# A weight quantizer's second pass moved from VectorE and GpSimd to VectorE and ScalarE

### Which function is being tuned?

```python
def weight_quant(w):
    scale = 1.0 / jnp.clip(jnp.mean(jnp.abs(w)), 1e-05)
    return jnp.clip(jnp.round(w * scale), -1, 1) / scale
...
# w1: (4096, 1024), w2: (1024, 4096), float32
x = x + attn_a(layernorm(x))     # 16 heads of 64, causal
x = x + ffn(layernorm(x))        # bit_linear(w1), conv of 3 taps, silu, bit_linear(w2)
x = x + attn_b(layernorm(x))     # differential attention, 8 head pairs, no mask
x = x + ffn(layernorm(x))        # the same w1 and w2
```

### What does the change do?

A unit of the second pass now goes one of two ways. Either VectorE scales it and adds MAGIC (which rounds it), and ScalarE writes the sign of the result less MAGIC as fp8; or VectorE does it alone in three operations. The planner takes the second way when a rounded unit still waits for ScalarE. GpSimd has no part in it. There are six buffers in place of four (the four of AXIN, and two tiles that are free at that time), each with a semaphore of its own; the first units may begin 1 us after the scale by the planner's clock, in place of 14, and a load waits for the fp8 result of six units before. Signs are put into ScalarE's order ahead of the exp of a step, and are part of the planner's model.

```diff
+WRING = 6
+NSIGN = 1
...
+def unit_buf(g, u):
+
+    k = u % WRING
+    return g["AXIN"][:, k * D:(k + 1) * D] if k < 4 else g["OS" if k == 4 else "XBW"][:, 0:D]
...
-                       wabs=1250, wscale=1000, wclip=1500)
+                       wabs=1250, wscale=1000, wround=800, wclip=2400)
...
+                    if work[0] == "wround" and len(signs) >= NSIGN:
+                        work = ("wclip", work[1])
...
+                        if work[0] == "wround":
+                            self.nrnd[work[1]] = len(self.nrnd)
+                            signs.append((start + 950, work[1]))
+                        else:
+                            self.nclp[work[1]] = len(self.nclp)
+                            stored(work[1], start + 2550)
...
-                    units.extend((clock + 14000 + 2600 * k, ("wclip", k)) for k in range(NUNIT))
+                    units.extend((clock + 1000, ("wround", k)) for k in range(WRING))
...
+        def signed(u, p):
+
+            self.act.setdefault(p, []).append(u)
+            self.nsgn[u] = len(self.nsgn)
+            stored(u, act + 150)
+
+        def stored(u, t):
+            self.sp.append((t, "wst", u))
+            if u + WRING < NUNIT:
+                self.sp.append((t + 1, "wld", NUNIT + u + WRING))
+                units.append((t + 8000, ("wround", u + WRING)))
+                units.sort()
...
-                done.append(max(t + 100, done[-1] if done else 0) + 170 + (4 - r) * 208)
+
+                serve(t)
+                while signs and signs[0][0] <= t and act + 200 <= t:
+                    u = signs.pop(0)[1]
+                    act = max(act, t) + 1080
+                    signed(u, p)
+                act = max(t + 100, act) + 170 + (4 - r) * 208
+                done.append(act)
...
+    def sign(u):
+
+        s.wait_ge(S["wround"], P.nrnd[u] + 1)
+        q = P.nst[u]
+        if q >= 4:
+            s.wait_ge(S["wst%d" % (q % 4)], 16 * (q // 4))
+        s.activation(g["WQ8"][:, q % 4 * D:(q % 4 + 1) * D], unit_buf(g, u), AF.Sign,
+                     bias=g["MAG"][:], saturate=False).then_inc(S["wsign"], 1)
+
+    for n in range(P.steps + 1):
+        for u in P.act.get(n, ()):
+            sign(u)
...
-    def ternary(u):
-
-        p_.wait_ge(S["wclip"], u + 1)
-        if u >= 4:
-            p_.wait_ge(S["wst%d" % (u % 4)], 16 * (u // 4))
-        p_.tensor_tensor(g["WQ8"][:, (u % 4) * D:(u % 4 + 1) * D],
-                         g["AXIN"][:, (u % 4) * D:(u % 4 + 1) * D],
-                         free_ap(g["MAG"], 0, [[0, D]]), OP.subtract,
-                         saturate=False).then_inc(S["wter"], 1)
...
+    def wround(u):
+
+        w = unit_buf(g, u)
+        v.wait_ge(S["ldv%d" % (u % WRING)], 16 * (u // WRING + 1))
+        v.tensor_scalar(w, w, g["PERS"][:, u // 32:u // 32 + 1], MAGIC, OP.mult, OP.add
+                        ).then_inc(S["wround"], 1)
+
     def wclip(u):
...
+        w = unit_buf(g, u)
+        v.wait_ge(S["ldv%d" % (u % WRING)], 16 * (u // WRING + 1))
+        v.tensor_scalar(w, w, g["PERS"][:, u // 32:u // 32 + 1], 1.0, OP.mult, OP.min)
+        v.drain()
+        v.tensor_scalar(w, w, -1.0, MAGIC, OP.max, OP.add)
+        q = P.nst[u]
+        if q >= 4:
+            v.wait_ge(S["wst%d" % (q % 4)], 16 * (q // 4))
+        v.drain()
+        v.tensor_scalar(g["WQ8"][:, q % 4 * D:(q % 4 + 1) * D], w, MAGIC, None, OP.subtract,
+                        saturate=False).then_inc(S["wclip"], 1)
...
-                v.memset(g["MAG"][:], MAGIC)
+                v.memset(g["MAG"][:], -MAGIC)
```

More of the change, by code:

```diff
@@ L94, in __init__ @@
         self.dve, self.pool, self.sp = [], [], []
+        self.act = {}
+        self.nrnd, self.nsgn, self.nclp = {}, {}, {}
         self.place()
@@ L98, in __init__ @@
         self.sp.sort()
+        self.nst = {u: k for k, u in enumerate(u for _, kind, u in self.sp if kind == "wst")}
     def step(self, n):
@@ L145, in serve @@
                     ready, work = units.pop(0)
[L147 to L156, removed]
+                    if work[0] == "wround" and len(signs) >= NSIGN:
+                        work = ("wclip", work[1])
+                    if work[0] == "wabs":
+                        n = work[1]
+                        self.sp.append((at.get(n - 4, start - 12000), "wld", n))
+                        at[n] = start + 1300
+                        if n == NUNIT - 1:
+                            wsum = True
+                    else:
+                        if work[1] < WRING:
+                            self.sp.append((start - 12000, "wld", NUNIT + work[1]))
+                        if work[0] == "wround":
+                            self.nrnd[work[1]] = len(self.nrnd)
+                            signs.append((start + 950, work[1]))
+                        else:
+                            self.nclp[work[1]] = len(self.nclp)
+                            stored(work[1], start + 2550)
                 else:
@@ L186, in place @@
         wsum = False
+        signs, act = [], 0
         n_pv = 0
@@ L297, in place @@
         serve(1 << 59)
+        while signs:
+            u = signs.pop(0)[1]
+            act = max(act, t) + 1080
+            signed(u, self.steps)
+            serve(1 << 59)
 def attn_sp(s, g, S, which, src, dst):
@@ L324, in qk, with ternary @@
             wload(bass.AP(wt.tensor, woff + c * 128, [[ww, 128], [128 * ww, DC], [1, 128]]))
-    def uload(n):
-        if n >= NUNIT + 4:
-            s.wait_ge(S["wter"], n - NUNIT - 3)
-        elif n >= NEARLY + 4:
+    def ternary(u):
+        if u in P.nsgn:
+            s.wait_ge(S["wsign"], P.nsgn[u] + 1)
+        else:
+            s.wait_ge(S["wclip"], P.nclp[u] + 1)
+    def uload(n):
+        u = n - NUNIT
+        if u >= 0:
+            if u >= WRING:
+                ternary(u - WRING)
+            elif u == 0:
+                s.wait_ge(S["xn"], TT)
+                s.wait_ge(S["xtr"], TT)
+            s.dma_start(unit_buf(g, u), unit_ap(dr, u)).then_inc(S["ldv%d" % (u % WRING)], 16)
+            return
+        if n >= NEARLY + 4:
             s.wait_ge(S["wabs"], n - NEARLY - 3)
@@ L333, in uload @@
             s.wait_ge(S["wabe"], n - 3)
[L334 to L340, removed]
+        s.dma_start(g["WU"][:, (n % 4) * D:(n % 4 + 1) * D], unit_ap(dr, n)
+                    ).then_inc(S["ldu%d" % (n % 4)], 16)
     for j in range(TT):
@@ L363, in attn_sp @@
         else:
-            s.wait_ge(S["wter"], k + 1)
-            s.dma_start(unit_out_ap(dr, k), g["WQ8"][:, (k % 4) * 1024:(k % 4 + 1) * 1024]
-                        ).then_inc(S["wst%d" % (k % 4)], 16)
+            ternary(k)
+            q = P.nst[k] % 4
+            s.dma_start(unit_out_ap(dr, k), g["WQ8"][:, q * D:(q + 1) * D]
+                        ).then_inc(S["wst%d" % q], 16)
     if P.causal:
-        s.wait_ge(S["wter"], NUNIT)
         for k in range(4):
@@ L600, in attn_act @@
         vev(j)
-    for n in range(P.steps):
+    def sign(u):
[8 more added lines that the diff above has]
+            sign(u)
+        if n == P.steps:
+            break
         c, gr, i, kt, r = P.step(n)
@@ L698, in attn_pool @@
             bias(*w)
-        elif kind == "wter":
-            ternary(*w)
         elif kind == "qk":
@@ L856, in wscale @@
         v.drain()
-    def wclip(u):
[L859 to L863, removed]
-        v.drain()
-        v.tensor_scalar(w, w, -1.0, MAGIC, OP.max, OP.add).then_inc(S["wclip"], 1)
+    def wround(u):
[3 more added lines that the diff above has]
+                        ).then_inc(S["wround"], 1)
+    def wclip(u):
+        w = unit_buf(g, u)
+        v.wait_ge(S["ldv%d" % (u % WRING)], 16 * (u // WRING + 1))
+        v.tensor_scalar(w, w, g["PERS"][:, u // 32:u // 32 + 1], 1.0, OP.mult, OP.min)
+        v.drain()
+        v.tensor_scalar(w, w, -1.0, MAGIC, OP.max, OP.add)
[5 more added lines that the diff above has]
+                        saturate=False).then_inc(S["wclip"], 1)
     def epi(G):
@@ L915, in attn_dve @@
             wabs(*w)
+        elif kind == "wround":
+            wround(*w)
         elif kind == "wclip":
@@ L1330 @@
              "oproj", "oadd", "ldu0", "ldu1", "ldu2", "ldu3", "wabe", "wabs", "wacc", "wsum",
-             "wclip", "wter", "wst0", "wst1", "wst2", "wst3", "lamsum", "lamexp", "lam", "lambc", "ovar", "opow", "ors"]
+             "wround", "wsign", "wclip", "ldv0", "ldv1", "ldv2", "ldv3", "ldv4", "ldv5",
+             "wst0", "wst1", "wst2", "wst3", "lamsum", "lamexp", "lam", "lambc", "ovar", "opow", "ors"]
 FFN_SEMS = ["ldx0", "ldx1", "ldw1_0", "ldw1_1", "ldw1_2", "ldw1_3", "ldw2_0", "ldw2_1",
@@ L1421, in attn_tiles @@
                 sb(st, "WV", DC * D, BF16); sb(st, "WQK", 4 * D, BF16); sb(st, "WST", 2 * D)
-                sb(st, "AXIN", 4 * D); sb(st, "XB", 2 * D, BF16)
+                sb(st, "AXIN", 4 * D)
+                with ExitStack() as wst:
+                    sb(wst, "XBW", D)
+                sb(st, "XB", 2 * D, BF16)
```

### What does the profiler show before the change?

The page is one execution under the profiler, slowest core; times in us unless marked ns, Lnnn a source line. Parts: engine busy times, 40 slices in busy tenths (PEclk is TensorE's granted clock), DMA queues, the critical chain, the costliest instruction groups (busy, mean ns, idle before and its releaser), DMA issues.

```text
span 2854.6 us, 54769 instructions; the slowest of 8 cores (2836.7 to 2854.6 us)
## 1 busy us (share of the span) xinstructions
PE 2267.9 (79%) x17540; PEld 1285.9 (45%) x17540; DVE 1798.9 (63%) x3510; ACT 1585.5 (56%) x2185; POOL 764.8 (27%) x616
## 2 busy tenths in 40 slices
PE   4888776686478888898499999999983678788897
PEld 2434332242345555564244555555541445455553
DVE  3377788832578888887233444544433678888885
ACT  2577544460455555553138999999930655555551
POOL 2222556600012332235223222221100023322432
PEclk9999877788679999999699999999997889999999
DMA  6467455417301001101422000100028001110000
GB/s 202 155 222 237 126 164 163 150 47 246 127 30 36 29 34 45 38 31 45 148 88 75 16 17 16 46 2 2 2 97 276 34 16 45 45 45 38 31 31 30
DMA packets 103866, 230.26 MB, mean 81 GB/s; under 512 B 8226, under 2 KB 57508, under 8 KB 102564
## 3 DMA queue, kind: packets, MB, share of 16 engines
q1 hardware_dynamic: 103588, 226.75, 24.3%
HBM read 184.78 MB, written 41.94 MB: 79 GB/s over the span
## 4 chain that ended last, share of the span: by engine, by line
PE 38%; DVEq 19%; DVE 18%; issue 9%; ACT 6%; DMA 6%; POOL 2%; SPq 1%; ACTq 0%; POOLq 0%
PE f_y L1049 6%; PE s L470 6%; DVEq L1271 5%; DVEq L1281 4%; DVE T L1269 4%; PE o0b L492 4%; PE m0b L430 4%; ACT PR L609 4%; PE f_h L1033 4%; PE s L418 3%; PE o1b L492 3%; DVE HQ L1315 2%; PE m0a L430 2%; ACT T L1132 2%; DVE U L1272 2%
## 5 line engine op out<-in xcount | busy, mean ns | idle before, releaser
L609 ACT ACTIVATE PR<-s,LC 128x1024 bf16<-128x1024 f32 (+1 forms) x832 | 839.8, 1067 | 267.1 <-PE s L470 217.6
L1049 PE MATMUL f_y<-W2T,HQ 128*128 128x512 fp8e4 x2048 | 544.1, 395 | 138.3 <-DVE HQ L1315 120.3
L1033 PE MATMUL f_h<-XQT,W1T 128*128 128x258 bf16 x4096 | 582.5, 290 | 87.4 <-DVE U L1272 81.2
L1033 PEld LDWEIGHTS f_h<-XQT,W1T 128*128 128x128 fp8e4 x4096 | 415.9, 103 | 270.1 <-issue 130.8
L1198 POOL TENSOR_TENSOR HS<-HS,SB 128x1024 f32<-128x1024 f32 x128 | 332.5, 2626 | 339.5 <-ACT SB L1161 339.2
L1141 ACT ACTIVATE HS<-U 128x256 f32<-128x256 f32 x512 | 211.1, 412 | 335.2 <-DVE U L1272 330.2
L1132 ACT ACTIVATE T<-f_h,CONVB,CONVP 128x256 f32<-128x256 f32 x512 | 283.9, 554 | 164.0 <-PE f_h L1033 160.4
L470 PE MATMUL s<-QT,KT 64*128 64x512 bf16 (+3 forms) x1664 | 329.6, 392 | 40.6 <-ACT PR L609 37.4
L1269 DVE SCALAR_TENSOR_TENSOR T<-f_h,CONVP,T 128x256 f32<-128x256 f32 x512 | 245.6, 480 | 171.1 <-ACT T L1132 134.0
L1049 PEld LDWEIGHTS f_y<-W2T,HQ 128*128 128x128 bf16 x2048 | 200.0, 100 | 336.3 <-issue 192.6
L1272 DVE SCALAR_TENSOR_TENSOR U<-f_h,CONVP,T 128x256 f32<-128x256 f32 x512 | 247.5, 483 | 40.5 <-issue 2.6
(11 more groups left out here) (146 smaller groups left out, 2866.6 us busy)
## 6 DMA issues: line engine op xcount, KB each, us to landing
WU<-w SPq DMA_DIRECT2D x64, 512.0 KB, 5.4
AXIN<-w SPq DMA_DIRECT2D x64, 512.0 KB, 4.2
AXIN<-x SPq DMA_DIRECT2D x32, 512.0 KB, 5.4
AXIN<-xb SPq DMA_DIRECT2D x32, 512.0 KB, 5.6
WST<-wqkv SPq DMA_DIRECT2D x24, 512.0 KB, 7.0
xa<-AXIN SPq DMA_DIRECT2D x16, 512.0 KB, 3.5
XIN<-xa SPq DMA_DIRECT2D x16, 512.0 KB, 5.5
W1T<-w1q SPq DMA_DIRECT2D x8, 1024.0 KB, 16.3
```

Source lines behind the costliest of these rows:

```text
L609: s.activation(free_ap(PR, (n % PRING) * 1024 + r * 128, w), free_ap(SC[n % 2], r * 128, w), AF.Exp, scale=0.125, bias=LC[:, 28 + c % 2:29 ...
L1033: mm = t.matmul(g["f_h%d" % (n % 3)][:, 0:XW], W1T[:, d * DH + ch * 128:d * DH + (ch + 1) * 128], XQT[:, x0 + d * XW:x0 + (d + 1) * XW], s ...
L1049: mm = t.matmul(g["f_y%d" % (2 * k + half)][:], HQ[:, (m % QRING) * TCH + k * 128:(m % QRING) * TCH + (k + 1) * 128], W2T[:, ch * D + half ...
```

### How fast was the old version?

| | before |
|---|---|
| time, median of 3 runs | 2852.41 us (2851.83 to 2855.8) |
| the profiled execution's own time, its span | 2856.08 us, 2854.6 us |
| busy share of the span: PE, DVE, ACT, POOL | 79%, 63%, 56%, 27% |
| first and last fp8 unit written by GpSimd begins | 304.3 us, 578.8 us |
| spans of the 8 cores | 2836.7 to 2854.6 us |

### What was predicted before the run?

VectorE was taken to bound attention beside the second pass; relieved, 142 steps take 180 us at the first pass's rate, about 207 at 85% ScalarE busy, saving near 65 us: 2787 us, 8 times in 10 between 2760 and 2822.

### Did it help?

Faster: a run takes 2.6% less time than it did.

The changed kernel takes 2779.47 us against 2854.03 us for the one before on the same chip: a ratio of 0.9736, 95% interval 0.9715 to 0.9757, or 74.6 us less. The ratio leaves out one execution of the changed kernel, 2936.1 us, in which one die ran at a granted clock of 0.80 in place of 0.92. The forecast was 2787 us.

The account below looks back on a forecast made before the run.

Parts of the forecast that it names:

- VectorE bounds the stretch: Causal attention beside the quantizer's second pass, 303 to 579 us: VectorE is the bound, busy 239 of 276 us.
- VectorE waits while GpSimd streams, perhaps for a shared path to memory: Second pass: a VectorE operation's 0.69 us minimum against 1.37 median means waiting during GpSimd streaming; the shared path was inferred.
- VectorE's work on the units falls from 161 to 81 us: Second pass: about 38 signed units at 0.7 us of VectorE and 26 three-operation units at 2.1 us.
- VectorE leaves the path: Attention beside the second pass: with some 81 us of unit work in place of 161, VectorE no longer sets the time.
- ScalarE becomes the limit at 85% busy: Same stretch: ScalarE, with 176 us of work, limits together with the waits of score, exp and value product.
- The sum: 142 steps in 207 us, 65 us saved after a deduction: Same stretch: 207 us is 69 less; a little off for signs waiting for VectorE leaves near 65 us saved.
- Signs that hold the exps, 1.8 us each, make it slower: ScalarE's order: 38 signs wait for late VectorE rounding; stretch 292 us, kernel about 2868 us; chance of slower 0.04.
- 44 us of signs: ScalarE in the same stretch: 38 signs of about 1.15 us each, added to its 132 us.

### Why was the prediction right?

The main cause of the gain is that GpSimd's fp8 operations no longer run beside VectorE's. With that operation taken out of the kernel before, and VectorE still doing two operations a unit in the old order (the clip at -1 left out), the kernel took 2787.51 us; with GpSimd given an operation of the same shape whose result nobody reads, it took 2861.44 us, 73.9 us more. VectorE's instructions were the same in both; they took 107.1 us for the units without that operation beside them and 163.5 us with it. Two smaller causes are not separated from this one: exps waited 16.2 us in place of 4.7 for constants that GpSimd prepares, and TensorE's granted clock averaged 0.76 in place of 0.90 in that stretch.

- *VectorE bounds the stretch.* Right. It was busy 239 of 276 us, and exps waited 129 us for scores; after the change they wait 28.5 us.
- *VectorE waits while GpSimd streams, perhaps for a shared path to memory.* Right, and it is the core of the result. In the trace of before, a VectorE operation of 0.69 us that starts during a GpSimd operation ends 0.55 us after it, having taken 2.22 us. The Trainium skill, "SBUF — State Buffer", section "Who interferes with whom", says that GpSimd and a VectorE operation in a two-port mode share a pair of ports as an exclusive lock: the one that starts first holds it for its whole instruction, and the other blocks fully and does not merely slow down. The trace agrees (2.22 us beside 0.69).
- *VectorE's work on the units falls from 161 to 81 us.* Half right: it fell to 110.9 us. 30 units were signed, not 38, and a signed unit cost 1.15 us of VectorE (34.4 us for 30), not 0.7, because its one operation often starts beside GpSimd's squares of the projections, 1.04 us each, which stayed where they were: 15 of the 30 started during one and took 1.54 us, the other 15 took 0.75. A unit of three operations took 2.25 us, not 2.1.
- *VectorE leaves the path.* Only in part, and this step held least. The chain of work that ended last, by its largest lines, before (301 to 579 us) and after (292 to 552 us; the last entry of a line is cut off):

```profile
by line: DVE AXIN L863 16.5%; DVEq L864 16.0%; DVEq L745 15.3%; issue 11.5%; PE m0a L430 5.5%; DVEq L783 5.0%; DVEq L876 3.9%; DVE AXIN L865 3.4%; DVEq L753 2.4%; ACT PR L609 2.2%; POOL WQ L666 2.2%; DVE NB L787 2.1%; DVEq L790 1.7%; DVE LC
```

```profile
by line: ACT PR L676 20.8%; issue 14.7%; PE s L524 10.8%; DVEq L925 8.7%; PE m0a L484 7.8%; PE o0a L546 5.7%; DVEq L930 4.7%; PE o1a L546 3.6%; DVEq L800 3.3%; ACT WQ L661 1.6%; DVE QT L799 1.6%; DVE AXIN L917 1.5%; DVEq L943 1.4%; DVE OPR 
```

L863 to L865 and L917 to L931 belong to the units; s, m0a, o0a and o1a are TensorE's scores, projections and value products; PR is the exp. VectorE and its queue (DVE, DVEq) make up 66% of the stretch in the first list and 21% in the second. So VectorE no longer bounds the stretch alone, but its time still counts. The changed kernel without signs had 37.5 us more work on VectorE; its last exp started 23 us later, and it took 2811.49 us, 0.984 of the time before in place of 0.9736. In the old order, a third operation put 44.8 us on VectorE and 48.0 us on the kernel (2835.55 against 2787.51 us).
- *ScalarE becomes the limit at 85% busy.* The size was right: it is busy 218 of 260 us, 84%. That it limits is not shown: the load is now level, with TensorE at 215 and VectorE at 186 us, and the chain above runs through ScalarE, TensorE and VectorE in like parts (22, 28 and 21%).
- *The sum: 142 steps in 207 us, 65 us saved after a deduction.* A little low, 74.6 us were saved. The same exps, the 131st to the 272nd, took 193 us in the changed kernel and 278 us before (mean of eight cores), 85 us less and not 69; 80 us of it reach the mean span and 75 the slowest cores. The term that was too large is ScalarE's: the forecast put 44 us of signs into these 142 exps, while the whole pass had 34.5 us of signs, spread over 203 exps. That the forecast came within 8 us is in part luck, since VectorE's work was put too low and ScalarE's too high.
- *Signs that hold the exps, 1.8 us each, make it slower.* No. All 30 signs together waited 6.5 us for VectorE.

The parts of the change can be put in a row, each with the whole computation. The third operation moved from GpSimd to VectorE, in the old order: 0.9922 of the time before. Six buffers, the earlier start and the changed order added: 0.984. ScalarE's 30 signs added: 0.9736. Moving the operation alone gives only about 22 of the 75 us, because VectorE pays for it with 45 us of its own; the signs and the new order win that back. How the step from 0.9922 to 0.984 divides between buffers, start and order stays open.

### What carries over to other kernels?

An operation given to an idle engine is not free if that engine stops the busy one: compare the shortest and the median duration of a busy engine's instruction, and if they are far apart, look in the timeline at what runs beside the long ones. Busy time in a profile can be waiting. Test it with an operation that nobody needs: it separates what an engine disturbs from what it delivers.

### What did the runs show of the hardware?

GpSimd stops some operations of VectorE and leaves others alone. With GpSimd's idle operation the mask multiply, with two inputs from SBUF, took 0.54 us on average and 0.42 without it. A small scaling of 2x2 numbers took 1.00 us on average in the kernel before and 0.22 in the kernel after: two of the four before started during a GpSimd operation and took 1.78 us, so a short operation can wait as long as a large one. The product that normalizes the attention's output reads one input from PSUM and one from SBUF. In the kernel before, 16 of its 42 operations from 285 to 640 us started during one of GpSimd's squares, and all 42 took between 0.41 and 0.43 us. The same section of the Trainium skill says that a VectorE instruction with at most one SBUF input and outside its two-port modes does not contend; this product agrees. The casts of projections, which read PSUM too, took 0.68 us in every run, but none of them in that stretch of the kernel before started during a GpSimd operation, so they do not show it.

```profile
295.07 1.04 POOL L650 TENSOR_TENSOR SQ<-QT 128x512 bf16<-128x512 bf16 x1 [6.12 <-DVEq L745]
...
295.51 0.42 DVE L787 TENSOR_TENSOR NB<-o0a,LC 128x256 bf16<-128x256 f32 x1
295.85 0.41 DVE L787 TENSOR_TENSOR NB<-o1a,LC 128x256 bf16<-128x256 f32 x1
```

```profile
L762 DVE TENSOR_SCALAR LC<-CIDF,LC 2x2 f32<-2x2 f32 x4 | 4.0, 1000 | 0.3
```

```profile
L817 DVE TENSOR_SCALAR LC<-CIDF,LC 2x2 f32<-2x2 f32 x5 | 1.1, 216 | 0.4
```

(A square and two of the products in the kernel before; then the 2x2 scaling from 290 to 640 us, in the kernel before and the kernel after.) ScalarE's sign shares the exps' table: with 30 signs among 320 exps the kernel after has as many table loads as the one before, four, and a sign takes 1.15 us beside an exp's 1.12.
